# Self attention: probabilities divided after the product with the values instead of before it

### What is the reference?

```python
def sdpa(q, k, v, causal):
    scale = 1.0 / np.sqrt(q.shape[-1])
    scores = jnp.einsum('bhqd,bhkd->bhqk', q * scale, k)
    scores = jnp.where(mask, scores, jnp.finfo(jnp.float32).min)
    p = jax.nn.softmax(scores.astype(jnp.float32), axis=-1).astype(q.dtype)
    return jnp.einsum('bhqk,bhkd->bhqd', p, v)

x = rms_norm(hidden_states, ln_in_w)
mixed = jnp.where(vm, x @ v_qkv, x @ l_qkv)
q, k, v = jnp.split(mixed, 3, axis=-1)           # then heads and rotary
ctx = sdpa(q, k, v, causal=True)
attn_out = jnp.where(vm, ctx @ v_dense, ctx @ l_dense)
hidden_states = residual + attn_out
```

### Which lines change?

The exponentials go undivided into the transposes and the product with the values. PE makes the sum of each head with eight more matmuls per tile: the stationary operand is a block of ones and zeros, the moving one the turned exponentials, and the result has the layout of the output (128 partitions x 256 elements), in the second half of the same PSUM bank. DVE then takes the reciprocal of these 256 columns and multiplies the undivided output by it, ACT rounds the result to its high part and POOL subtracts to get the low part. The sums and reciprocals of 16 elements on DVE and the multiplication of 1,024 elements on POOL fall away, and so do ten of the fourteen matmuls that keep PE busy in the tail.

```diff
@@ -507,6 +507,42 @@
             .then_inc(self.ready, 1)
 
 
+class Undivided(Softmax):
+
+    def __init__(self, core, n, place, ring, read_job, head_cols, banks=(0, 2)):
+        super().__init__(core, n, place, ring, read_job, banks)
+        self.inv, self.out = (place(s, [P, BT, head_cols]) for s in ("inv", "out"))
+        self.ready = self.exp_done
+        self.inv_done = core.sem(f"s{n}_inv")
+        self.out_high = core.sem(f"s{n}_out_high")
+        self.out_low = core.sem(f"s{n}_out_low")
+
+    def divide_output(self, dve, t, k, job, n):
+
+        at = self.core.psum[:, self.ring.bank(job), :]
+        dve.wait_ge(self.ring.full_of(job), self.ring.filled(job, t))
+        dve.wait_ge(self.out_low, BT * t + k + 1)
+        dve.reciprocal(self.inv[:, k, :], at[:, n:2 * n]).then_inc(self.inv_done, 1)
+        dve.wait_ge(self.inv_done, BT * t + k + 1)
+        dve.tensor_tensor(self.out[:, k, :], at[:, 0:n], self.inv[:, k, :], ALU.mult).then_inc(self.ring.empty_of(job), 1)
+
+    def high(self, act, t, k, job, dst):
+        act.wait_ge(self.ring.empty_of(job), self.ring.drained(job, t))
+        act.activation(dst, self.out[:, k, :], ACT.Copy).then_inc(self.out_high, 1)
+
+    def begin(self, pool):
+
+        pool.sem_inc(self.out_low, BT)
+
+    def low_ready(self, t, k):
+
+        return BT + BT * t + k + 1
+
+    def low(self, pool, t, k, dst, high):
+        pool.wait_ge(self.out_high, BT * t + k + 1)
+        pool.tensor_tensor(dst, self.out[:, k, :], f32(high), ALU.subtract).then_inc(self.out_low, 1)
+
+
 def turn_probabilities(pe, core, soft, ring, t, k):
 
     pe.wait_ge(soft.ready, BT * t + k + 1)
@@ -1526,10 +1562,11 @@
     dense = [w.rearrange("p (c m) -> p c m", c=DC) for w in core.weight(n, "dense")]
     norm = Norm(core, n, "experts", "eps6", xn, ring_x, "xo")
     turned = Halved(core, n, norm, ring_x, ["xv", "xo"], None, xh, xl, f"g{n}", None)
-    soft = Softmax(core, n, place, ring2, ["pt01", "pt11"])
+    soft = Undivided(core, n, place, ring2, ["pt01", "pt11"], D)
+    per_head = place("per_head", [P, 2, HD])
     following = NextWeights(core, n + 1)
     probs = lambda c, s: 4 * (s // 2) + 2 * c + s % 2
-    rotated, out_high, cleared, mixed, passed = (core.sem(f"{s}{n}") for s in ("rotated", "out_high", "cleared", "mixed", "passed"))
+    rotated, cleared, mixed, passed, selected = (core.sem(f"{s}{n}") for s in ("rotated", "cleared", "mixed", "passed", "selected"))
     tile = lambda k: slice(k * P, (k + 1) * P)
 
     with nc.Block() as block:
@@ -1544,19 +1581,29 @@
                     pool.wait_ge(ring1.empty_of(f"qk{k}"), ring1.drained(f"qk{k}", t))
                     pool.tensor_tensor(turned_qk[:, k, :], by_cos[:, k, :], by_sin[:, k, :], ALU.add).then_inc(rotated, 1)
 
+            def low_outputs(t):
+                for k in range(BT):
+                    soft.low(pool, t, k, ol[:, :, tile(k)], oh[:, :, tile(k)])
+
             def late(t):
                 rotate(t)
                 norm.invert(pool, t + 1)
+                if not first(t):
+                    low_outputs(t - 1)
                 following.split(pool, t, cleared)
-                soft.divide(pool, t, 0)
-                soft.divide(pool, t, 1)
 
             def head():
                 norm.invert(pool, 0)
                 pool.memset(vals[:, :, :, :, :], 0.0).then_inc(cleared, 1)
+                pool.memset(per_head[:, :, :], 0.0).then_inc(selected, 1)
+                soft.begin(pool)
+                pool.wait_ge(selected, 1)
+                for s in range(2):
+                    pool.memset(per_head[64 * s:64 * s + 64, s, :], 1.0).then_inc(selected, 1)
+                pool.wait_ge(selected, 3)
                 late(0)
 
-            sweep(pool, head, late, lambda: None)
+            sweep(pool, head, late, lambda: low_outputs(NB - 1))
 
         @block.tensor
         def _(pe):
@@ -1612,18 +1659,22 @@
                     pe.wait_ge(ring2.empty_of(f"pt{k}{i}"), ring2.drained(f"pt{k}{i}", t))
                 pe.wait_ge(ring1.empty_of(f"v{k}"), ring1.drained(f"v{k}", t))
                 pe_wait_free(pe, ring2, job, t)
-                pe.wait_ge(core.begun, 1)
+                pe.wait_ge(selected, 3)
                 for c in range(DC):
                     for b in range(2):
                         for s in range(4):
                             done = pe.matmul(psum[32 * s:32 * s + 32, ring2.bank(job), c * P + b * SEQ:c * P + (b + 1) * SEQ],
                                              vals[:, 2 * k + b, 4 * c + s, :, :], pt[:, k, probs(c, s), b * SEQ:(b + 1) * SEQ],
                                              start=True, stop=True)
+                for c in range(DC):
+                    for s in range(4):
+                        done = pe.matmul(psum[32 * s:32 * s + 32, ring2.bank(job), D + c * P:D + (c + 1) * P],
+                                         per_head[:, :, :], pt[:, k, probs(c, s), :], start=True, stop=True)
                 done.then_inc(ring2.full_of(job), 1)
 
             def project_out(t, k):
                 job = f"d{k}"
-                pe.wait_ge(ring2.empty_of(f"av{k}"), ring2.drained(f"av{k}", t))
+                pe.wait_ge(soft.out_low, soft.low_ready(t, k))
                 pe_wait_free(pe, ring2, job, t)
                 for c in range(DC):
                     done = three(pe, psum[:, ring2.bank(job), :], [o[:, c, tile(k)] for o in (oh, ol)],
@@ -1671,7 +1722,7 @@
 
             def tail():
                 pe.wait_ge(soft.less_done, BT * NB)
-                keep_clock(pe, core, 3, 14)
+                keep_clock(pe, core, 3, 4)
                 for k in range(BT):
                     turn_probabilities(pe, core, soft, ring2, NB - 1, k)
                     weigh(NB - 1, k)
@@ -1710,8 +1761,7 @@
                 done.then_inc(ring1.empty_of(job), 1)
 
             def keep_output(t, k):
-                output_high(act, core, ring2, f"av{k}", oh[:, :, tile(k)],
-                            psum[:, ring2.bank(f"av{k}"), 0:D].rearrange("p (c t) -> p c t", c=DC), out_high, t)
+                soft.high(act, t, k, f"av{k}", oh[:, :, tile(k)])
 
             def head():
                 turned.high_of_bank(act, 0)
@@ -1768,9 +1818,7 @@
                    .then_inc(ring1.empty_of(job), 1)
 
             def outputs(t, k):
-                output_low(dve, core, ring2, f"av{k}", ol[:, :, tile(k)],
-                           psum[:, ring2.bank(f"av{k}"), 0:D].rearrange("p (c t) -> p c t", c=DC), oh[:, :, tile(k)], out_high,
-                           BT * t + k + 1, t)
+                soft.divide_output(dve, t, k, f"av{k}", D)
 
             def head():
                 norm.stats(dve, 0)
@@ -1786,8 +1834,6 @@
                 keep_values(copy, 1, 0, 1)
                 soft.less_top(dve, 0, 1)
                 turned.low_of_bank(dve, 1)
-                for k in range(BT):
-                    soft.sums(dve, 0, k)
 
             def step(u):
                 rotate(u, 0)
@@ -1801,9 +1847,7 @@
                 keep_values(copy, 1, u, 1)
                 soft.less_top(dve, u, 1)
                 turned.low_of_bank(dve, u + 1)
-                soft.sums(dve, u, 0)
                 add_experts(dve, core, ring2, ("d0", "d1"), mixed, u - 1)
-                soft.sums(dve, u, 1)
 
             def tail():
                 for k in range(BT):
```

### What did one profiled run look like?

One profiled execution on the slowest core, in us unless ns is written; L12 is line 12 of the kernel. 1 busy time (PEld: TensorE's weight loads), 2 busy tenths in 40 slices (PEclk: granted clock), 3 DMA queues, 4 the chain that ended last, 5 costly groups with the idle time before them and its releaser, 6 DMA issues. The chain is left out here.

```text
span 1285.0 us, 34069 instructions
## 1 busy us (share of the span) xinstructions
PE 1187.6 (92%) x13230; PEld 1031.6 (80%) x13230; DVE 775.9 (60%) x1524; ACT 539.4 (42%) x1067; POOL 434.3 (34%) x591
## 2 busy tenths in 40 slices
PE   4999999999897898888788889999998999998998
PEld 4899998899787566665455569999996999997998
DVE  5654554566387668777588944554444556444765
ACT  3655655222343355454466621111114665563322
POOL 3443333111244242433466623333332433431000
PEclk8999999999899999999899999999999999999999
DMA  6121122000000000000111100000000312211000
GB/s 220 44 74 49 41 55 60 9 8 5 25 25 17 4 3 3 2 3 1 35 35 34 34 14 13 14 23 12 12 12 13 80 41 55 67 41 33 18 24 24
DMA packets 47929, 41.14 MB, mean 32 GB/s; under 512 B 3400, under 2 KB 41488, under 8 KB 47760
## 3 DMA queue, kind: packets, MB, share of 16 engines
q1 hardware_dynamic: 47648, 40.52, 11.3%
q10 hardware_dynamic: 240, 0.06, 0.0%
HBM read 21.69 MB, written 2.10 MB: 19 GB/s over the span
## 5 line engine op out<-in xcount | busy, mean ns | idle before, releaser
L445 PE MATMUL psum<-p_xh,w_h 128*128 128x256 f32 (+2 forms) x912 | 258.4, 283 | 5.1 <-DVE p_xl L412 2.2
L447 PE MATMUL psum<-p_xh,w_l 128*128 128x256 f32 (+2 forms) x912 | 255.9, 281 | 0.0
L446 PE MATMUL psum<-p_xl,w_h 128*128 128x256 f32 (+2 forms) x912 | 255.7, 280 | 0.0
L506 POOL TENSOR_TENSOR p_e<-p_e,p_inverse 128x1024 f32<-128x1024 f32 x64 | 122.2, 1909 | 248.5 <-DVE p_inverse L502 248.5
L445 PEld LDWEIGHTS psum<-p_xh,w_h 128*128 128x128 f32 (+2 forms) x912 | 167.8, 184 | 10.1 <-DVE p_xl L412 3.6
L446 PEld LDWEIGHTS psum<-p_xl,w_h 128*128 128x128 f32 (+2 forms) x912 | 167.8, 184 | 0.6
L447 PEld LDWEIGHTS psum<-p_xh,w_l 128*128 128x128 f32 (+2 forms) x912 | 167.9, 184 | 0.0
L486 DVE TENSOR_REDUCE p_top<-psum 128x16 f32<-128x1024 f32 x64 | 77.9, 1217 | 128.7 <-PE psum L852 123.4
L445 PE MATMUL psum<-w_h,p_hid_h 128*128 128x256 f32 (+1 forms) x352 | 111.9, 318 | 0.0
L446 PE MATMUL psum<-w_l,p_hid_h 128*128 128x256 f32 (+1 forms) x352 | 109.8, 312 | 0.0
L447 PE MATMUL psum<-w_h,p_hid_l 128*128 128x256 f32 (+1 forms) x352 | 109.7, 312 | 0.0
(11 more groups left out here) (200 smaller groups left out, 2861.8 us busy)
## 6 DMA issues: line engine op xcount, KB each, us to landing
p_vals<-p_staged SPq DMA_DIRECT2D x64, 256.0 KB, 4.4
w_raw<-in_w SPq DMA_DIRECT2D x24, 256.0 KB, 3.6
w_raw<-in_w SPq DMA_DIRECT2D x8, 536.0 KB, 3.6
w_raw<-in_w SPq DMA_DIRECT2D x8, 384.0 KB, 3.3
raw_w<-in_w SPq DMA_DIRECT2D x4, 512.0 KB, 7.4
out<-x SPq DMA_DIRECT2D x8, 256.0 KB, 2.1
x<-in_x SPq DMA_DIRECT2D x1, 1792.0 KB, 13.6
raw_w<-in_w SPq DMA_DIRECT2D x1, 1024.0 KB, 15.2
```

What stands on the lines that cost most here:

```text
L445: pe.matmul(out, sh, mh, start=start, stop=False)
L446: pe.matmul(out, sh, ml, start=False, stop=False)
L447: return pe.matmul(out, sl, mh, start=False, stop=stop)
L506: pool.tensor_tensor(self.e[:, k], self.e[:, k], wide(self.inverse[:, k, :], 2, SEQ), ALU.mult)\
```

### What were the times without the change?

| what | value |
|---|---|
| time, median of 3 runs | 1287.29 us (1285.61 to 1288.05) |
| the profiled execution: its own time / its span in the trace | 1286.81 us / 1285.0 us |
| PE busy over the span | 1187.6 us (92%) |
| DVE busy over the span | 775.9 us (60%) |
| ACT busy over the span | 539.4 us (42%) |
| POOL busy over the span | 434.3 us (34%) |
| 429 to 592 us, most of self attention: PE / DVE / ACT / POOL busy | 144.59 / 126.75 / 79.94 / 60.52 us of 163 us |
| granted TensorE clock from 429 to 592 us | 1.00 |

### What was expected?

The prediction took DVE's chain through maximum, subtraction and low parts to close each pass. From 1287.3 us, 14.7 us for seven passes and 1 us for the tail gave 1303, less some slack 1302 us, range 1292 to 1309 us.

### Did it help?

New time over old: 1.027, so slower.

| what | before | after |
|---|---|---|
| time, median | 1286.45 us (4 runs, 1279.4 to 1288.05) | 1321.03 us (4 runs, 1317.47 to 1323.05) |
| ratio of the times | | 1.027, 95% interval 1.0247 to 1.0292 |
| span of the profiled execution | 1285.0 us | 1320.1 us |
| PE / DVE / POOL busy | 1187.6 / 775.9 / 434.3 us | 1205.1 / 781.9 / 415.9 us |
| mean granted TensorE clock | 0.983 | 0.968 |

The kernel became 2.7% slower, by 34.6 us. The last line of the table shows that all of it arose in the stage that was changed, 36.2 us in this pair of traces. DVE, which got the new reciprocals and lost the sums, was busy for only 6 us longer. So the loss is mainly waiting, and a slower PE.

What follows compares the result with a forecast made beforehand.

Steps and rivals of the forecast that it cites:

- 2.1 us more in each of the seven passes: Loop, tile 1: reciprocal of 1.74 us plus about 0.35 us of later rotation and inverse root; 14.7 us in all.
- a little slack: Elsewhere in the kernel: some slack was to take a little back from the 1303 us sum, giving 1302 us.
- The price of the reciprocal: On DVE: 6.2 ns an element, so about 1.74 us for 256 elements and 3.5 us for two reciprocals.
- The way to the other side: DVE's reciprocal: mostly fixed cost, about 0.5 us for 256 elements, kernel near 1281 us; chance of faster by over 0.2%: 0.12.
- Tile 0 is paid for: Loop, tile 0: sums removed before the rotation, with earlier transposes, just pay for the new reciprocal of about 1.74 us.
- DVE's maximum, subtraction and low parts close the pass: Loop: this DVE chain sets the pass; PE waits 0.79 us for the subtraction and 0.40 us for low parts.
- The clock was not in the sum: TensorE's clock in the loop: the prediction's sum held no term for it.
- The tail: After the loop: division and ten fillers go, two reciprocals and a hop to POOL join the output chain; about +1 us.
- The extra matmuls: On PE: the new matmuls that make the sums of each head, about 0.5 us per tile.

### Why was the prediction wrong?

The prediction said 1302 us: 2.1 us more in each of the seven passes of the loop, +14.7 us, and +1 us in the tail, less a little slack. The measured time was 1321.03 us, 34.6 us above before. The direction and the reason for it, a long reciprocal in a chain that DVE's order forms, were right. Three steps failed: that the reciprocal of the first of the two 128-token tiles of a pass (tile 0) is paid for, that a pass stays closed by DVE's work alone, and that nothing is lost by TensorE's clock.

The main cause: DVE's reciprocal of 128x256 takes 1.757 us, it stands twice in each pass, and both stand in one chain that goes round the loop, from PE's value product of tile 0 over DVE, POOL, DVE and ACT to PE's scores of tile 1. With a copy of the same size (0.42 us) in place of both, everything else of the change kept, the kernel took 1288.89 us, so 32.1 of the 34.6 us go with their length; part of that is lost by the lower clock that PE's longer waits bring.

Point by point:

1. **The price of the reciprocal.** It was worked out from two small ones (2 elements 166 ns, 16 elements 253 ns) as about 1.74 us. It measured 1.757 us. Right. The way to the other side that was held open, that most of its cost is fixed and 256 elements take 0.5 us, falls.
2. **Tile 0 is paid for.** This step failed. The prediction said that for tile 0 the removed sums and the earlier transposes just pay for the reciprocal, so that a pass grows by 2.1 us for tile 1 alone. The rotation of tile 0 did come sooner after the end of DVE's work for the pass before (1.1 us instead of 1.8 us), but then DVE stood idle for 2.36 us until PE had done the value product, so the room was in the wrong place. At a granted clock of 1.00 a pass took 22.82 us with copies for both tiles, 24.14 us with a copy for tile 1 and the reciprocal for tile 0, and 25.49 us with both reciprocals: each adds 1.32 to 1.35 us over a copy, its whole length. So a pass at this clock grew by 3.14 us over the 22.35 us before, not by 2.1 us, which is 22.0 us in seven passes instead of 14.7 us.
3. **DVE's maximum, subtraction and low parts close the pass.** The prediction took PE's waits for this work of DVE as what sets the length of a pass. This step missed the path. Before, PE waited for it (0.79 us, and 0.40 us in the loading of weights). After, PE waits for ACT instead, whose rounding of tile 1's output stands ahead of the copies of the turned queries and keys. Before, it waited only for the value product; now it waits for the second reciprocal, and PE stands 3.15 us before the scores. With that rounding put behind the copies, the kernel took 1307.5 us, 13.5 us less.
4. **The clock was not in the sum.** This step failed as well: the clock was put at nothing, without a reason. PE's granted clock was 1.00 in the loop before. After, PE idles in two long gaps a pass (1.85 us, and 2.2 to 3.15 us), the clock then falls to 0.50 for a while, and a pass takes 27.3 us instead of 25.5. With filler matmuls, whose result nobody reads, in both gaps the clock held 1.00, every pass took 25.5 us and the time was 1312.92 us, 8.1 us less. The Trainium skill, "TensorE: Matmul & The Clock Gate", section "HAM oscillation — how this bites in real kernels", describes a loop whose waits for DMA of about 3 to 5 us let the clock fall in every iteration, so that the next work starts slow. The trace agrees in kind, with shorter waits, for ACT and DVE instead of DMA: five of the six full passes had granted clocks of 0.87 or 0.88, and one stayed at 1.00.
5. **The tail.** About +1 us was forecast for the work behind the last pass. From the first transposes of the tail to the first statistics of the next stage it was 605.71 to 616.64 us = 10.9 us before and 636.92 to 652.70 us = 15.8 us after, while the way from the last turned rows to those transposes shrank from 8.0 us (597.71 to 605.71) to 5.7 us (631.24 to 636.92): +2.5 us together. Too small, of little weight.
6. **The extra matmuls.** About 0.5 us a tile was forecast, and with them and all the hops, but with copies for the reciprocals, the kernel is 2.6 us above before (ratio 1.0025, 1.0014 to 1.0035). They matter little. This run also says something on the 1281 us that were held possible for a short reciprocal: DVE was busy for 1.8 us less in each pass than before (16.06 against 17.84 us) and PE's wait for POOL's division was gone, and yet a pass took 22.82 us against 22.35 us, because PE now waited 1.78 us for ACT's copies.

The sum in the terms that were measured, as medians: 2.6 us with both reciprocals replaced by copies, 24.0 us for their length with the clock held at 1.00 by fillers (1312.92 less 1288.89), 8.1 us for the clock (1321.03 less 1312.92). The middle term is 2.67 us in each of seven passes, 18.7 us, and the rest falls to the tail and to differences between executions. By the stage's own length in the profiled executions the same three terms are 2.7, 21.8 and 11.6 us (187.3, 190.1, 211.9 and 223.5 us from the first rotation to the next stage), so the clock's share is known to a few microseconds only.

### What carries over to other kernels?

When a short instruction becomes a long one, follow who stands behind it on each in-order engine, also on engines that are mostly idle: here an activation of 0.4 us on ACT, which had held up nothing before, held up the copies that PE needed, and moving it behind them gave back 13.5 us. A head start elsewhere on the same engine pays for nothing if that engine then waits for another; count the chain, not the engine's busy time. And where PE gets longer waits in each pass, look at the granted clock of the pass too, and price a waiting PE at more than the wait.

### What did the runs show of the hardware?

The reciprocal of DVE has a cost per element of its own: 166 ns for 2 elements a partition, 253 ns for 16 and 1,757 ns for 256, which is (1757 - 166) / 254 = 6.3 ns an element. (The first two read SBUF and the third PSUM; what that makes was not measured apart.) A subtraction from PSUM took 424 ns for 256 and 1,224 ns for 1,024, or 1.04 ns an element. The Trainium skill, "VectorE: DVE Perf Modes", section "Walkthrough: the 8-slice pipeline in each mode", tells that the reciprocal is made by an iterative division with a repeat count of 8. In the traces the reciprocal is slower per element than the subtraction by a factor of six; that the repeats are the reason is not shown by a run here.

The clock did not follow a gap every time. With gaps of 1.86 and 1.8 us in each pass (a copy for tile 1, the reciprocal for tile 0) it stayed at 1.00 for five passes and fell in the sixth. With gaps of 0.5 and 3.1 us (the reciprocal for tile 1 alone) it fell in all six, and with 0.5 and 1.8 us (copies for both) in none. With fillers in the larger gap only, and thus a single gap of 1.86 us, it fell in five of six. And in the kernel after, one pass with gaps of 1.85 and 3.15 us ran at 1.00 throughout. What decides it was not settled; with both gaps filled it did not fall in the loop.
